# Counts that start at zero, a log table loaded at the head of the norm stages, and a gate moved one turn ahead

## The chip, the cores and the metric

The kernel runs on the 8 cores of one Trainium2 chip. Every core runs the same program on its own half of one sequence: core 2b takes the first 256 tokens of sequence b behind 256 zeroed ones, core 2b + 1 all 512 tokens, and each writes 256 tokens of output. No core talks to another. The metric is device time in microseconds of the slowest core, as the median of several runs. On each core five engines work from their own instruction streams: TensorE (PE, matmul), VectorE (DVE), ScalarE (ACT), GpSimd (POOL) and SyncE (SP, which issues the DMAs). They meet only at semaphores.

## The reference, cut to what matters

Two layers on x of 4 sequences x 512 tokens x 256 channels. Every sub-layer reads a layer norm of the residual x and adds its result to x.

```
x = x + memory(layernorm(x))        # layer 0: 16 heads of width 16
    q, k = l2norm(x Wq), l2norm(x Wk); v = ln(x Wv); xc = silu(conv4(x))
    m_t = sigmoid(xc gamma) m_{t-1} + sigmoid(xc ig) k v      # a scan over tokens
    out = ln(ln(m) q) sigmoid(xc og) Wo
x = x + moe(layernorm(x))           # h = attention on rmsnorm (16 heads of 128), causal softmax
    h = hid + attn(rmsnorm(hid)); out = h + top4of16_experts(rmsnorm(h)) + shared(rmsnorm(h))
x = x + delta(layernorm(x))         # layer 1: gated delta rule, 16 heads of 128
    q, k, v = silu(conv4(x W)); q, k = l2norm; beta = sigmoid; g = -exp(A) softplus(..)
    S = S exp(g); S = S + k (beta (v - k S)); o = q S / sqrt(128)
    out = rmsnorm(o) * o_norm_w * silu(x Wg + bg) @ Wo        # the gate of this change
x = x + down(silu(gate x) * up x)   # feed-forward, 1024 wide
```

## The kernel before, in words

Channels lie on the 128 partitions (two halves, KC = 2) and tokens on the free axis, so every product is a matmul of a weight block with a tile of up to 512 tokens. The program is a row of stages: ln0, memory, ln1, attention, rms2, experts, ln2, delta, ln3, feed-forward. Each stage is one block with a barrier over all engines at its end; there its semaphores are cleared and given back, and the next stage starts from the barrier. Inside a stage each engine's order is written out by hand, and every step waits on semaphores for what it reads and for the buffer that it overwrites.

**Counts.** A stage counts its steps with Tally objects (L120): a step of turn t waits until a count has reached a value. Steps that look back (turn t - 2, say) would ask for negative values in the first turns. For that each Tally is primed: at the head of a stage each engine adds AHEAD = 4 turns to every count that it gives (`prime`, L129), one semaphore instruction for each count, and every waited value is 4 turns higher. In the memory stage PE primes 14 counts, ACT 20, DVE 15 and POOL 1; in attention PE 5, ACT 6, POOL 4, DVE 5; in experts PE 3, ACT 5, POOL 2, DVE 3; in delta PE 13, ACT 23, DVE 16, POOL 10; in the feed-forward PE 3, ACT 2, DVE 1. The norm stages use plain semaphores.

**Norm stages** (L152) work on two token tiles. PE multiplies by a matrix of 1/256 (L202) for the means, DVE subtracts them (L241), ACT squares (L217), PE makes the variances (L208), ACT takes Ln and Exp of them (L222, L224), DVE scales (L249 or L253), and where the next stage wants it ACT and DVE split the result in two parts (L234, L265). ACT loads the table set that has Ln and Exp (L219) between the squares and the first Ln; rms2 has no means and starts with the squares. In the gaps PE runs fills, products of a spare tile that nobody reads (`fill`, L145): 4 after the means, 1 after the first variance, 14 after the second.

**The start** (L2160): SP issues six loads (x; five matrices in one load; small columns; vectors; two pieces of memory weights), waits for the first four, and ACT copies the matrices into the spare tile. Then the barrier opens ln0.

**The delta stage** (L1286) handles 16 heads as 8 pairs in a pipeline of 10 turns of 9 steps: part A (projections, convolutions) of pair i, part B (the triangular inverse, 7 levels) of pair i - 1, part C (the chunk recurrence and the output) of pair i - 2. Each engine runs the parts of a step in an order of its own (`turns`, L1427). Turn 8 holds B of the last pair and C of the pair before; turn 9 holds C of the last pair alone. In C, ACT makes silu of the gate in step 1 (L1820) with a table of its own, and loads the Ln/Exp table again in step 3 (`LOGS_NEXT`, L1781). In step 5 ACT makes the reciprocal root (L1845, L1847), DVE multiplies o by the weight and the root (L2011), POOL multiplies by the gate (L2100), and PE multiplies by Wo (L1666). In turn 9 PE also runs fills (`spare`, L1586): 1 after each product of the chain, 4 and 3 at two other places.

## Time and profile before

| | |
|---|---|
| median of 3 runs | 953.48 us (953.02 to 954.21) |
| the profiled execution | 956.53 us, its span on the slowest core (core 4) 954.8 us |
| spans of the 8 cores | 942.0 to 954.8 us |
| granted clock, mean of a core | 0.962 to 0.980 |
| PE busy | 865.4 us, 91% of the span |
| DVE, ACT, POOL busy | 612.8, 573.1, 516.5 us |
| fills in the norm stages | 95 (ln 76, rms2 19), 29.3 us busy |

How to read it: a busy PE is not a PE at its peak, since most of this kernel is a chain in which PE, DVE, ACT and POOL wait for one another; what an edit is worth is read in its own stage, from the wait that ends last there. The time is that of the slowest core, and the cores differ by 12.8 us though they do the same work. The granted clock is a mean over a stretch between two levels, 1.2 GHz (0.50) and 2.4 GHz (1.00).

### The profile page before, as it was taken

How to read it: one execution, taken by the hardware profiler on the slowest of the kernel's cores; microseconds unless marked ns; L12 is line 12 of the kernel's file. 1: busy time of each engine (PE TensorE's matmuls, PEld its weight loads, DVE VectorE, ACT ScalarE, POOL GpSimd, SP SyncE). 2: the span in 40 equal slices, each digit the busy share in tenths (PEclk: the TensorE clock that was granted, in tenths of full speed). 3: DMA queues.
4: the chain of work that ended last, by engine and by line, in shares of the span. 5: the costliest groups of instructions: out<-in, count | busy, mean ns of one | idle time of the engine just before them, and what ended most of it. 6: DMA issues, size and time to landing. Idle time of an engine off the chain costs nothing. (4 is left out here: it accounts for less than half of the span.)

```text
span 954.8 us, 16434 instructions; the slowest of 8 cores (942.0 to 954.8 us)
## 1 busy us (share of the span) xinstructions
PE 865.4 (91%) x4941; PEld 698.0 (73%) x4941; DVE 612.8 (64%) x1291; ACT 573.1 (60%) x1277; POOL 516.5 (54%) x754
## 2 busy tenths in 40 slices
PE   5976999999969999966899999999999999989878
PEld 3425777777747888743778888888888888879656
DVE  2643555555535988476879787887978888755221
ACT  2755555555536666467585866768686685845332
POOL 0012555555304766223978787787877778786100
PEclk9977999999988999997999999999999999999899
DMA  5201245121003322043100101010010100000000
GB/s 147 74 1 72 86 180 194 48 62 47 1 0 104 94 66 61 1 119 118 40 14 23 53 23 63 23 31 33 24 62 24 63 5 30 2 12 1 1 0 12
DMA packets 20134, 48.07 MB, mean 50 GB/s; under 512 B 4656, under 2 KB 7856, under 8 KB 19152
## 3 DMA queue, kind: packets, MB, share of 16 engines
q1 hardware_dynamic: 20048, 47.02, 15.5%
q8 instruction: 42, 0.69, 0.3%
q14 instruction: 44, 0.36, 0.1%
HBM read 46.68 MB, written 0.33 MB: 49 GB/s over the span
## 5 line engine op out<-in xcount | busy, mean ns | idle before, releaser
L2088 POOL TENSOR_TENSOR dl_kq<-dl_kq,dl_dec 128x256 f32<-128x256 f32 x112 | 81.6, 729 | 71.8 <-PE dl_k L1548 71.8
L1548 PE MATMUL dl_k<-dl_kq,dl_ks 128*128 128x128 f32 (+1 forms) x896 | 110.6, 275 | 2.9 <-POOL dl_ks L2091 2.0
L1548 PEld LDWEIGHTS dl_k<-dl_kq,dl_ks 128*128 128x128 f32 x896 | 106.4, 192 | 4.8 <-issue 2.7
L1513 PE MATMUL dl_a<-XN_part,dl_w_part 128*128 128x512 f32 (+2 forms) x384 | 83.7, 356 | 8.0 <-DVE dl_yq L1895 5.1
L804 POOL TENSOR_TENSOR att_prob<-att_prob,att_inv 128x128 f32<-128x128 f32 (+1 forms) x64 | 45.5, 720 | 66.6 <-DVE att_inv L833 66.6
L2091 POOL TENSOR_TENSOR dl_ks<-dl_ks,dl_dec 128x256 f32<-128x256 f32 x112 | 80.7, 721 | 0.0
L1802 ACT ACTIVATE dl_z<-dl_t 64x128 f32<-64x128 f32 x192 | 52.0, 271 | 36.3 <-PE dl_t L1574 32.7
L1513 PEld LDWEIGHTS dl_a<-XN_part,dl_w_part 128*128 128x128 f32 x384 | 59.3, 192 | 18.1 <-DVE dl_yq L1895 7.1
L1974 DVE TENSOR_TENSOR dl_tm<-dl_tm,dl_t 128x256 f32<-128x256 f32 x112 | 46.0, 415 | 38.0 <-PE dl_t L1583 36.4
L1166 POOL TENSOR_TENSOR moe_up_part<-moe_up,moe_up_part 128x512 fp32r<-128x512 f32 x25 | 35.9, 1440 | 57.1 <-ACT moe_up_part L1108 57.1
L1574 PEld LDWEIGHTS dl_t<-dl_tm,dl_mt 128*128 128x128 f32 x384 | 47.4, 190 | 21.0 <-issue 14.1
L1574 PE MATMUL dl_t<-dl_tm,dl_mt 128*128 128x128 f32 x384 | 53.6, 282 | 9.1 <-ACT dl_ts L1789 8.5
L592 PE MATMUL att_lin<-XN_part,att_qk_part 128*128 128x512 f32 x192 | 53.2, 416 | 6.5 <-POOL att_qk_part L784 6.5
L827 DVE CUSTOM_DVE_ANT_0 att_s<-att_s,causal 128x128 f32<-128x128 f32 (+1 forms) x64 | 31.8, 497 | 42.3 <-PE att_s L610 40.9
L1583 PEld LDWEIGHTS dl_t<-dl_z,dl_ts 128*128 128x128 f32 x384 | 49.7, 190 | 10.1 <-ACT dl_z L1802 6.1
L1583 PE MATMUL dl_t<-dl_z,dl_ts 128*128 128x128 f32 x384 | 56.1, 286 | 0.6 <-ACT dl_z L1802 0.6
L2089 POOL TENSOR_TENSOR dl_kq<-dl_kq,dl_dec 128x128 f32<-128x128 f32 x112 | 53.7, 480 | 0.0
L1789 ACT ACTIVATE dl_ts<-dl_t 128x256 f32<-128x256 f32 x96 | 31.7, 378 | 32.7 <-PE dl_t L1556 32.6
L592 PEld LDWEIGHTS att_lin<-XN_part,att_qk_part 128*128 128x128 f32 x192 | 36.5, 197 | 14.5 <-ACT att_qk_part L695 6.9
L728 ACT ACTIVATE att_prob<-att_s,att_negmax 128x128 f32<-128x128 f32 (+1 forms) x64 | 33.8, 528 | 22.1 <-PE att_t L619 16.0
L1953 DVE TENSOR_TENSOR dl_mt<-dl_k,dl_level_mask 128x256 f32<-128x256 f32 x96 | 40.4, 421 | 9.4 <-PE dl_k L1548 8.7
L852 DVE TENSOR_TENSOR HID<-HID,att_o_ps 128x512 f32<-128x512 f32 x32 | 22.0, 689 | 34.1 <-PE att_o_ps L640 34.1
(275 smaller groups left out, 2336.8 us busy)
## 6 DMA issues: line engine op xcount, KB each, us to landing
dw_proj<-in_delta_w SPq DMA_DIRECT2D x8, 1152.0 KB, 5.6
att_w<-in_attn_w SPq DMA_DIRECT2D x16, 512.0 KB, 4.5
moe_up<-in_ff_up SPq DMA_DIRECT2D x5, 1024.0 KB, 6.8
dl_beta<-beta_rows SPq DMA_DIRECT2D x16, 256.0 KB, 3.4
moe_down<-in_ff_down SPq DMA_DIRECT2D x5, 512.0 KB, 7.6
dw_out<-in_delta_w SPq DMA_DIRECT2D x8, 256.0 KB, 5.3
moe_share<-route_rows SPq DMA_DIRECT2D x8, 256.0 KB, 3.5
moe_up<-in_ff_up SPq DMA_DIRECT2D x1, 1280.0 KB, 7.6
```

What stands on the lines that cost most here:

```text
L592: mm = nc.tensor.matmul(out[:], weight, parts[x][:, c, :], start=w + x + c == 0, stop=(w, x) == PARTS[-1] and c == KC - 1)
L804: nc.gpsimd.tensor_tensor(part, part, inv[:, u % 2, i:i + 1].broadcast_to([P, (i + 1) * P]), ALU.mult).then_inc(normed.sem, 1)
L1513: mm = nc.tensor.matmul(out[:, 0:width], w_parts[w][:, b, (KC * m + c) * P:(KC * m + c + 1) * P], rhs(x, c), start=n == 0, stop=n == len(p ...
L1548: mm = nc.tensor.matmul(bank_k[b][:, c * CH:c * CH + reads * HALF], ks[p][:, at], second, start=True, stop=True)
L1574: mm = nc.tensor.matmul(bank_t[b][:, q * CH:(q + 1) * CH], seconds, firsts[:, q * per:(q + 1) * per], start=True, stop=True)
L1583: mm = nc.tensor.matmul(bank_t[b][:, q * CH:(q + 1) * CH], ts[:, b, q, :], both, start=True, stop=True)
L1802: nc.scalar.activation(chunks(z, b)[rows].rearrange("p (q two) h -> p q two h", two=2)[:, :, half, :], own, ACT.Copy, scale=-1.0).then_inc ...
L1953: nc.vector.tensor_tensor(part, both[:, :, 0], bcast(mask, 1, NC_), ALU.mult).then_inc(b_m.sem, 1)
L1974: nc.vector.tensor_tensor(part, part, got, ALU.add if l else ALU.subtract).then_inc(b_tm.sem, 1)
L2088: nc.gpsimd.tensor_tensor(halves_of(keys, 1), halves_of(keys, 1), bcast(d[:, :, 0], 2, half), ALU.mult).then_inc(b_kd.sem, 1)
L2089: nc.gpsimd.tensor_tensor(halves_of(queries, 1), halves_of(queries, 1), bcast(d[:, nb // 2:, 0], 2, half), ALU.mult).then_inc(b_qd.sem, 1)
L2091: nc.gpsimd.tensor_tensor(first, first, bcast(d[:, :, 1], 2, half), ALU.mult).then_inc(b_ks.sem, 1)
```

## The change

1. Counts start at zero: `prime` and its calls are gone from all stages, and a wait for a value below zero asks for zero.
2. The start waits for x, one matrix and the small columns; vectors and the other matrices are loaded behind them and awaited by SP in ln0's block. The spare tile is filled with ones by DVE instead of copied by ACT.
3. The fills of the norm stages become 1, 0 and 12 (from 4, 1 and 14).
4. In every norm stage ACT loads the Ln/Exp table first, ahead of the squares.
5. The last pair's gate silu is made in turn 8, step 5 (`SILU_LAST`), with a table load ahead of it and one of the Ln/Exp table behind it; the loads at L1820 in turn 9 and at L1781 in turn 9 go.
6. For the last pair POOL multiplies o by the gate as soon as o is there, into the gate's tile, and DVE's multiplication by weight and root comes last; PE waits for DVE.
7. In turn 9 the fills after three kinds of chain products become 2 (from 1).

```diff
-    def prime(self, eng):
-        eng.sem_inc(self.sem, AHEAD * self.per)
-
     def at(self, turn, n=None):
-        return self.sem, (AHEAD + turn) * self.per + (self.per if n is None else n)
+        return self.sem, max(0, turn * self.per + (self.per if n is None else n))
...
-def norm_stage(..., then=None, fills=(4, 1, 14)):
+def norm_stage(..., then=None, fills=(1, 0, 12), loading=None):
...
+        @block.sync
+        def _(sp):
+            if loading is not None:
+                sp.wait_ge(*loading)
...
         def _(act):
+            nc.scalar.preload_act_table_set(LN_EXP)
             for t in range(NT):
...
-            nc.scalar.preload_act_table_set(LN_EXP)
             for t in range(NT):
                 act.wait_ge(var_ready, t + 1)
...
-            for x in pe_gives:
-                x.prime(pe)
...
+    SILU_LAST = (5, 2)
...
                         mm.then_inc(c_rl.sem, 1)
-                        spare(i, 1)
+                        spare(i, 2)
...
-                    pe.wait_ge(*c_gate.at(i, b + 1))
+                    pe.wait_ge(*(c_gate if i < PAIRS - 1 else c_nrm).at(i, b + 1))
...
-                if (s, k) == LOGS_NEXT:
+                if (s, k) == LOGS_NEXT and i <= PAIRS:
...
+            def silu_gate(i, b):
+                act.wait_ge(*a_took.at(i, GT0 + b + 1))
+                act.wait_ge(*c_gate.at(i - 1, b + 1))
+                nc.scalar.activation(gate[:, b, :], gate_raw[i % 2][:, b, :], ACT.Silu).then_inc(c_gs.sem, 1)
...
-                if s == 1 and k < PB:
-                    act.wait_ge(*a_took.at(i, GT0 + k + 1))
-                    act.wait_ge(*c_gate.at(i - 1, k + 1))
-                    nc.scalar.activation(gate[:, k, :], gate_raw[i % 2][:, k, :], ACT.Silu).then_inc(c_gs.sem, 1)
+                if s == 1 and k < PB and i < PAIRS - 1:
+                    silu_gate(i, k)
+                if i == PAIRS - 2 and (s, k) == SILU_LAST:
+                    silu_gate(i + 1, 0)
+                    silu_gate(i + 1, 1)
+                    nc.scalar.preload_act_table_set(LN_EXP)
...
-                    nc.vector.scalar_tensor_tensor(o[:, b, :], o[:, b, :], w_on, onorm[:, b, :], ALU.mult, ALU.mult).then_inc(c_nrm.sem, 1)
+                    if i == PAIRS - 1:
+                        dve.wait_ge(*c_gate.at(i, b + 1))
+                        dve.wait_ge(*c_sq.at(i, b + 1))
+                    nc.vector.scalar_tensor_tensor(o[:, b, :], (o if i < PAIRS - 1 else gate)[:, b, :], w_on, onorm[:, b, :], ALU.mult, ALU.mult).then_inc(c_nrm.sem, 1)
...
-                    pool.wait_ge(*c_nrm.at(i, k + 1))
-                    nc.gpsimd.tensor_tensor(o[:, k, :], o[:, k, :], gate[:, k, :], ALU.mult).then_inc(c_gate.sem, 1)
+                    pool.wait_ge(*(c_nrm if i < PAIRS - 1 else c_o).at(i, k + 1 if i < PAIRS - 1 else None))
+                    nc.gpsimd.tensor_tensor((o if i < PAIRS - 1 else gate)[:, k, :], o[:, k, :], gate[:, k, :], ALU.mult).then_inc(c_gate.sem, 1)
...
-                        sp.dma_start(K.mats[:], dram["mats"][:]).then_inc(loaded, 16)
+                        sp.dma_start(K.mats[:, MEAN_C], dram["mats"][:, MEAN_C]).then_inc(loaded, 16)
                         sp.dma_start(K.small[:], dram["small"][:]).then_inc(loaded, 16)
-                        sp.dma_start(K.vec[:], dram["vec"][:]).then_inc(loaded, 16)
+                        sp.dma_start(K.vec[:], dram["vec"][:]).then_inc(others_in, 16)
+                        sp.dma_start(K.mats[:, EYE], dram["mats"][:, EYE]).then_inc(others_in, 16)
+                        sp.dma_start(K.mats[:, MEAN_C + 1:], dram["mats"][:, MEAN_C + 1:]).then_inc(others_in, 16)
...
-                        sp.wait_ge(loaded, 64)
-                    @block.scalar
-                    def _(act):
-                        act.wait_ge(loaded, 64)
-                        nc.scalar.activation(K.spare[:], K.mats[:, 0:T // P, :].rearrange("p m n -> p (m n)"), ACT.Copy).then_inc(spare_made, 1)
-                        act.wait_ge(spare_made, 1)
-                norm_stage(nc, "ln0", K, X, XN, True, EPS5)
+                        sp.wait_ge(loaded, 48)
+                    @block.vector
+                    def _(dve):
+                        nc.vector.memset(K.spare[:].bitcast(F32), 1.0).then_inc(spare_made, 1)
+                        dve.wait_ge(spare_made, 1)
+                norm_stage(nc, "ln0", K, X, XN, True, EPS5, loading=(others_in, 48))
```

Where the instructions stand, PE in ln0, before (ln_psm are the means, ln_psf the fills, ln_psv the variances):

```order
L202 MATMUL ln_psm<-X,mats 128x256 x4
L149 MATMUL ln_psf<-spare 128x512 x4
L208 MATMUL ln_psv<-ln_squares,mats 128x256 x2
L149 MATMUL ln_psf<-spare 128x512
L208 MATMUL ln_psv<-ln_squares,mats 128x256 x2
L149 MATMUL ln_psf<-spare 128x512 x14
L161 UNCONDITIONAL_BRANCH
```

and in the change:

```order
L201 MATMUL ln_psm<-X,mats 128x256 x4
L143 MATMUL ln_psf<-spare 128x512
L207 MATMUL ln_psv<-ln_squares,mats 128x256 x4
L143 MATMUL ln_psf<-spare 128x512 x12
L155 UNCONDITIONAL_BRANCH
```

Both variances now follow one fill, and the tail is 12 fills. The same holds in the other norm stages.

ACT in rms2, from the branch into the stage on, before:

```order
L212 UNCONDITIONAL_BRANCH
L217 ACTIVATE rms_squares<-HID 128x2x256 x2
L219 ACT_TABLE_LOAD
L222 ACTIVATE rms_logvar<-rms_psv,small 128x256
L224 ACTIVATE rms_rstd<-rms_logvar 128x256
L222 ACTIVATE rms_logvar<-rms_psv,small 128x256
L224 ACTIVATE rms_rstd<-rms_logvar 128x256
```

and in the change:

```order
L211 UNCONDITIONAL_BRANCH
L213 ACT_TABLE_LOAD
L217 ACTIVATE rms_squares<-HID 128x2x256 x2
L221 ACTIVATE rms_logvar<-rms_psv,small 128x256
L223 ACTIVATE rms_rstd<-rms_logvar 128x256
L221 ACTIVATE rms_logvar<-rms_psv,small 128x256
L223 ACTIVATE rms_rstd<-rms_logvar 128x256
```

The table load has moved ahead of the squares; in rms2 nothing else stands ahead of them.

ACT at the end of step 5 of delta's turn 8 (dl_onorm is the root of the pair before, dl_ts and dl_z are the last pair's inverse), before:

```order
L1802 ACTIVATE dl_z<-dl_t 64x2x64 x4
L1845 ACTIVATE dl_onorm<-dl_c,small 128x256
L1847 ACTIVATE dl_onorm<-dl_onorm 128x256
L1789 ACTIVATE dl_ts<-dl_t 128x256 x2
L1802 ACTIVATE dl_z<-dl_t 64x2x64 x4
```

and in the change:

```order
L1769 ACTIVATE dl_z<-dl_t 64x2x64 x4
L1819 ACTIVATE dl_onorm<-dl_c,small 128x256
L1821 ACTIVATE dl_onorm<-dl_onorm 128x256
L1775 ACT_TABLE_LOAD
L1775 ACTIVATE dl_gate<-dl_gate_raw 128x256 x2
L1794 ACT_TABLE_LOAD
L1756 ACTIVATE dl_ts<-dl_t 128x256 x2
L1769 ACTIVATE dl_z<-dl_t 64x2x64 x4
```

Two table loads and the last pair's two silus now stand ahead of the next dl_ts.

ACT at the start of turn 9 (dl_u is the first step of the last pair's recurrence), before:

```order
L1802 ACTIVATE dl_z<-dl_t 64x2x64 x4
L1810 ACTIVATE dl_kst<-dl_c 128x384 x2
L1816 ACTIVATE dl_tt<-dl_t 128x512 x2
L1820 ACT_TABLE_LOAD
L1820 ACTIVATE dl_gate<-dl_gate_raw 128x256 x2
L1830 ACTIVATE dl_u<-dl_c 128x256 x3
L1781 ACT_TABLE_LOAD
L1835 ACTIVATE dl_o<-dl_c 128x2x128
```

and in the change:

```order
L1769 ACTIVATE dl_z<-dl_t 64x2x64 x4
L1782 ACTIVATE dl_kst<-dl_c 128x384 x2
L1788 ACTIVATE dl_tt<-dl_t 128x512 x2
L1804 ACTIVATE dl_u<-dl_c 128x256 x3
L1809 ACTIVATE dl_o<-dl_c 128x2x128
```

The two loads and the silus are gone from the turn.

## Rows read from the trace of the kernel before

**Rows 1.** The cores view: span, mean granted TensorE clock.

```profile
core 0: 950.4 us, clock 0.969
...
core 4: 954.8 us, clock 0.962
```

**Rows 2.** DMA issues: KB each, us from issue to landing.

```profile
vec<-in_vec SPq DMA_DIRECT2D x1, 17.0 KB, 4.8
...
small<-in_small SPq DMA_DIRECT2D x1, 3.5 KB, 3.7
```

**Rows 3.** Timeline, first 20 us, core 4: start us, length, engine, line, [idle <-releaser].

```profile
6.99 0.63 ACT L2174 ACTIVATE spare<-mats 128x512 fp32r<-128x512 f32 x1 [4.97 <-DMA vec<-in_vec]
...
8.14 3.75 PE L202 MATMUL ln_psm<-X,mats 128*128 128x256 f32 x8 [8.14 <-PEq L2159]
...
11.33 2.27 PE L149 MATMUL ln_psf<-spare 128*128 128x512 f32 x4
...
15.60 3.53 PE L149 MATMUL ln_psf<-spare 128*128 128x512 f32 x14
```

**Rows 4.** Timeline, start of the memory stage, core 4.

```profile
19.97 0.33 SPq L2151 DMA_DIRECT2D causal<-in_causal  x1
...
21.41 0.69 DVE L459 TENSOR_REDUCE mem_w_sum<-memory_w 128x32 f32<-128x512 f32 x1 [3.76 <-issue]
...
22.16 6.54 PE L313 MATMUL mem_p<-XN,memory_w 128*128 128x512 f32 x8 [3.02 <-issue]
...
34.08 0.72 ACT L389 ACTIVATE mem_k_rs<-mem_k_rs,small 128x512 f32<-128x512 f32 x1
```

**Rows 5.** Timeline, the same stretch, core 7.

```profile
20.00 0.33 SPq L2151 DMA_DIRECT2D causal<-in_causal  x1
...
31.42 0.72 ACT L389 ACTIVATE mem_k_rs<-mem_k_rs,small 128x512 f32<-128x512 f32 x1
```

**Rows 6.** Windows 22.1:28.5, core 4: busy PE, PEld, DVE, ACT, POOL; clock; DMA.

```profile
22.10:28.50 6.40, 6.34 (x8) 2.72 (x9) 6.11 (x9) 2.51 (x3) 0.00 (x0) 0.54 1.04 281
```

**Rows 7.** The same window, core 7.

```profile
22.10:28.50 6.40, 6.32 (x15) 2.96 (x16) 6.12 (x10) 3.00 (x4) 0.00 (x0) 1.00 0.91 244
```

**Rows 8.** Timeline, norm stage ln1, core 4.

```profile
75.19 1.02 PE L208 MATMUL ln_psv<-ln_squares,mats 128*128 128x256 f32 x4
...
77.13 0.47 ACT L222 ACTIVATE ln_logvar<-ln_psv,small 128x256 f32<-128x256 f32 x1
```

**Rows 9.** Timeline, norm stage rms2, core 4.

```profile
280.81 0.47 ACT L222 ACTIVATE rms_logvar<-rms_psv,small 128x256 f32<-128x256 f32 x1 [1.25 <-PE rms_psv L208]
```

**Rows 10.** Timeline, start of the delta stage, core 4.

```profile
409.89 0.35 SPq L1444 DMA_DIRECT2D dl_level_mask<-in_level_mask  x1
...
411.53 1.98 ACT L1683 ACTIVATE dl_w_part<-dw_proj 128x512 fp32r<-128x512 f32 x4 [3.15 <-issue]
...
412.06 1.88 PE L1480 MATMUL dl_k<-XN,dw_b 128*16 128x512 f32 x4 [2.98 <-issue]
```

**Rows 11.** Timeline, delta turn 8, core 4.

```profile
879.38 0.38 ACT L1789 ACTIVATE dl_ts<-dl_t 128x256 f32<-128x256 f32 x1 [2.07 <-PE dl_t L1556]
```

**Rows 12.** Timeline, delta turn 9, core 4.

```profile
894.24 1.28 ACT L1820 ACT_TABLE_LOAD   x1
...
896.17 0.36 ACT L1830 ACTIVATE dl_u<-dl_c 128x256 f32<-128x256 f32 x1
```

**Rows 13.** Windows 898:908, core 4, columns as in rows 6.

```profile
898.00:908.00 10.00, 9.46 (x33) 6.92 (x34) 1.45 (x4) 2.05 (x3) 0.00 (x0) 0.52 0.01 2
```

**Rows 14.** Timeline, end of delta turn 9, core 4.

```profile
910.93 0.71 PE L1634 MATMUL dl_c<-dl_r,dl_tt 128*128 128x128 f32 x4 [0.28 <-DVE dl_r L1990]
...
916.70 0.82 DVE L2011 SCALAR_TENSOR_TENSOR dl_o<-dl_o,vec,dl_onorm 128x256 f32<-128x256 f32 x1 [0.32 <-ACT dl_onorm L1847]
...
917.67 0.72 POOL L2100 TENSOR_TENSOR dl_o<-dl_o,dl_gate 128x256 f32<-128x256 f32 x1 [0.43 <-DVE dl_o L2011]
```

**Rows 15.** Windows 929.2:950.2, core 4: the feed-forward stage.

```profile
929.20:950.20 21.00, 20.98 (x96) 17.86 (x96) 3.40 (x8) 6.92 (x17) 0.00 (x0) 1.00 0.00 1
```

44 lines of the change are left out of this document (4 added, 40 removed).

## The prediction

> **What bounds the kernel now.** I read the view of the cores first. The time is that of core 4, which ends last, with a span 4.4 us above core 0's and a lower mean clock [rows 1]. So two things count: work that every core waits for, and clock that core 4 loses. Next I read the DMA issues and the timeline, from the top, at each place the change touches. PE is busy for 91% of the span, but a chain through all engines sets most stages; so each edit is priced by the wait that ends last in its own stage, and the page's shares are left aside. The windows come last, for the clock.
>
> The reader should see four things. At the start nothing runs before the vectors land: ACT's copy follows them, and PE follows ACT [rows 2, 3]. At the start of the memory stage SP issues its first DMA, but DVE and PE begin 1.4 and 2.2 us later with no releaser shown ("issue") [rows 4]. In ln1 the variances are ready, and ACT's Ln comes almost a microsecond later [rows 8]. In delta's last turn, ACT loads two tables and makes two silus inside the chain [rows 12], and DVE and POOL multiply one after the other at its end [rows 14].
>
> **The change part by part**, in us, minus being a gain.
>
> *Start.* Now ACT waits for the vectors until 6.99 and copies for 0.63; PE begins at 8.14 [rows 3]. After the change the small columns are the last load awaited. They land 3.7 after their issue and the vectors 4.8 [rows 2], 1.1 sooner, and they are issued one DMA earlier, 0.33 by the length of such an issue [rows 4]. The copy's 0.63 goes too: 2.06, so −2.1. If x or the matrix lands as late as the vectors, only the copy goes, −0.6; if the smaller matrix load speeds the others by 0.5, −2.6. The two loads of memory weights are issued two DMAs later, under 1 us; they have ln0's 11 us to land in, and I cost that at nothing.
>
> *Fills of ln0.* The stage ends with PE's 14 fills, 3.53 long, 0.25 each [rows 3]. Two of these go and the one between the variances, 3 × 0.25 = 0.75, and the second variance no longer stands behind a fill: −1.0. The bounds are far apart. If PE's tail were not the end at all, its whole 3.53 would go. On the other side, the four fills after the means took 2.27, 0.57 each [rows 3], twice as long; with TensorE busy for 3 fills (1.7) less ahead of the tail, its 12 may still run so, 12 × 0.57 = 6.8 instead of 3.0, +2.8 to what I take. I take −1.0, by the row of the 14.
>
> *Increments.* In the memory stage, from SP's DMA at 19.97, DVE comes 1.44 later after 15 increments and PE 2.19 later after 14 [rows 4]: 96 and 156 ns for each. In delta ACT comes 1.64 later after 23 and PE 2.17 after 13 [rows 10]: 71 and 167 ns. The delay follows the count on three engines, with nothing else between the branch and the first instruction. So without them the engines start with SP. What is late next in the memory stage is DVE's convolution, and I take a little under its 1.44, −1.3 (bounds 0 and PE's 2.19). In delta PE's products are first in the chain, −2.0 (between ACT's 1.64 and PE's 2.17). In attention ACT's 6 increments at 0.071 set the start, −0.4; in the experts PE's 3 at 0.16 lie beside ACT's 5 at 0.07, −0.4; in the feed-forward PE is busy to the end [rows 15], so its 3 at 0.16 count whole, −0.45. Each could be nothing if the start is late for another reason; then their total of 4.55 goes.
>
> One page speaks against this. The Trainium skill ("Advanced Engine Details and Errata", section "DMA Bandwidth Details") puts a semaphore increment at about one cycle on this chip. By it 14 increments would take a few hundredths of a us and this item would be worth nothing; the rows above are what no such price explains, and I go by the rows.
>
> *Clock in the memory stage.* On core 4 the first 6.4 us run at a granted clock of 0.54, PE's eight products take 6.54 [rows 4, 6]; core 7 has 1.00 there with the same busy PE [rows 7]. From SP's DMA to the first Ln it is 34.08 − 19.97 = 14.11 on core 4 and 31.42 − 20.00 = 11.42 on core 7 [rows 4, 5]: 2.69 is what the half clock costs. PE stood still for 3.02 ahead of the stage [rows 4]; with 2.19 of increments gone 0.83 is left. I take it that core 4 keeps its clock, −2.7 on core 4 only; the bounds are 0 and −2.7.
>
> *Table load first.* In ln1 the variances are ready at 75.19 + 1.02 = 76.21, and Ln starts at 77.13 [rows 8], behind a table load of 1.28 like the one in rows 12: 0.92 exposed. The load moves under the wait for the means, −1.0 with the fill between the variances gone (bounds −0.9 and −1.2). ln2 has the same pattern, −1.0. In ln3 the tail of fills ends the stage as in ln0, −0.75 for three fills (0 to −1.3). In rms2 nothing precedes the squares, so the load now delays them by up to 1.28; but there Ln waited 1.25 for PE behind the load [rows 9], so the old load was hidden. The delay is 1.28 if the squares are first in the chain, 0 if the branch into the stage lets the load run early; I take about the middle, +0.5.
>
> *Silu moved.* In turn 9 the stretch from the load at 894.24 to `u` at 896.17 is 1.93: 1.28 of load, 0.65 of two silus [rows 12]. In turn 8 this and a second load come ahead of `ts`, 1.93 + 1.28 = 3.21, and `ts` waited 2.07 for PE [rows 11]: +1.2 is left over. ACT may have slack again later in that turn: −0.8 to +1.2, I take +1.2. In turn 9 PE has to make the product that `u` reads in any case, so of the 1.93 about half is exposed: −1.0. Sum +0.2. What is late next there is PE.
>
> *Gate.* At the end DVE multiplies from 916.70 for 0.82, then POOL from 917.67 for 0.72, to 918.39 [rows 14]. POOL's product moves under the root, and DVE's becomes the last: at its present length it ends at 917.52, −0.9. If the wait for POOL's semaphore (0.43) goes in part too, −1.2; I take −1.1.
>
> *Added fills.* Nine fills are added in turn 9's chain. At full clock one is 0.25 and the idle before the next product is 0.28 [rows 14], so they fit barely; at the half clock that core 4 has for 10 us there [rows 13] one takes 0.5 and pushes by about 0.2 each: 0 to +2, I take +0.3.
>
> **Sum.** −2.1 − 1.0 − 1.3 − 0.4 − 0.4 − 0.45 − 2.0 − 1.0 − 1.0 − 0.75 + 0.5 + 0.2 − 1.1 + 0.3 = −10.5 on every core, and −2.7 on core 4. Core 4's span becomes 954.8 − 13.2 = 941.6, core 0's 950.4 − 10.5 = 939.9 [rows 1]; core 4 stays the slowest. With the 1.73 between span and time that is 943.3 for the profiled execution of 956.53, −13.2. The median of the runs lies 3.05 below that execution: 953.48 − 13.2 = 940.3.
>
> **Rivals.**
> - *The increments are free.* The engines start late for another reason, and that part does nothing. 4.55 comes back, and the still time of 3.02 before the memory stage with it, so 2.7 of clock: 940.3 + 7.25 = 947.5. For it: the wait is labelled "issue" only. Against it: the delay grows with the count on each engine. Chance 0.08.
> - *Thinner fills drop the clock.* With 12 fills for 14 and one for four, TensorE comes into three stages (memory, attention, delta) cold. At 2.7 a stage [rows 4, 5] that is +8.1: 948.4. For it: core 4 has 0.54 after a gap behind 14 fills [rows 6]. Against it: the gap shrinks by more than the fills do. Chance 0.10. The Trainium skill ("TensorE: Matmul & The Clock Gate", section "Part 1: The HAM clock gate") has half rate as the state from which activity brings the engine up; the fills of 0.57 ahead of those of 0.25 in ln0 agree with it [rows 3].
> - *The tail's clock returns as well.* Denser fills keep the full clock where core 4 had 0.52 for 10 us with PE busy for 9.46 [rows 13]. 9.46 × 0.48 = 4.5 could return, of which fills, that nobody waits for, are about half: 2.3, and 938.0. For it: the fills of this very turn are doubled. Against it: PE shows busy there already, and the clock fell all the same. Chance 0.13.
> - *Slower: the feed-forward falls to half clock.* There PE is busy for 20.98 of 21.00 us at 1.00 [rows 15]; at half rate it takes 21 more. This is slower than before only if it costs over 13.2, so if more than 13.2 / 21, or 63%, of the stage runs so. For it: the stage is entered behind two fills less. Against it: a stage with PE always busy should keep the clock, and full rate holds there now. 953.5 − 13.2 + 21 = 961.3, chance 0.02.
>
> **How the numbers follow.** Forecast 0.62, rivals 0.33 together, and 0.05 for a mixture that I do not see. The forecast's own range is 937 to 945, from its bounds: start ±1, rms2 and silu ±1, the clock of core 4 up to +2.7. The range that should hold 8 in 10 reaches to the tail's rival below and towards the first two above, 935.5 to 947.0. A measurement of this kernel tells about 0.2%, 1.9 us, from no change: faster means below 951.6, which all but the last rival give. Faster 0.95, the same 0.03, slower 0.02.
>
> **What the changed profile would show.** PE's first product at about 6.0. First instructions of DVE, ACT and PE within 0.3 of SP's DMA in memory and delta; if 1.4 to 2.2 remain, the increments were free. Granted clock 1.00 on core 4 in the first 6 us of the memory stage, and the first Ln 11.4 behind SP. Ln directly behind the variances in ln1 and ln2; Ln later in rms2. In turn 8 `ts` behind a table load instead of PE; in turn 9 `u` 1 us sooner. PE's last products released by DVE. The forecast is wrong if the slowest core loses clock in a stage where core 4 lost none before, or if the chain of a stage hangs on what I took for hidden.

## The result, and the profile after

The changed kernel takes 936.93 us (936.1 to 937.41 over 4 runs), against 953.48 before; its ratio to the kernel before is 0.9825, with a 95% interval of 0.9805 to 0.9844. Run again beside the experiments it took 937.39 us, ratio 0.9836 (0.9819 to 0.9853). The forecast was 940.3 with a range of 935.5 to 947.0. So the direction and the range held, and the gain was larger than forecast: 16.5 us instead of 13.2. Some runs of these kernels, up to 1027 us, fall into a slower state in which cores of one die or both show a lower clock; times and ratios here leave them out, so that e3 below has one run and f1 two.

The cores view of the changed kernel, which answers to [rows 1]:

```profile
core 2: 935.1 us, clock 0.975
...
core 4: 930.6 us, clock 0.981
```

Core 4, the slowest before, is now among the fastest; core 2 ends last. Which core ends last changes from one execution to the next: in the 18 executions of the kernel before whose spans were compared, core 4 was last in 6 and six other cores shared the remaining 12. And it was not core 4 alone that gained. A table shows where, in us: the mean over the eight cores, read from each core's timeline between landmarks (the first DMA that SP issues in a stage, the last addition to the residual at its end; a change is the difference of the rounded values).

| stretch | before | after | change | counts back (e1) | counts alone (e7) |
|---|---|---|---|---|---|
| to PE's first product | 8.2 | 5.8 | −2.4 | 6.0 | 8.1 |
| ln0 | 11.1 | 10.0 | −1.1 | 9.9 | 11.1 |
| memory | 48.2 | 45.1 | −3.1 | 47.8 | 46.0 |
| ln1 | 14.6 | 13.6 | −1.0 | 13.6 | 14.6 |
| attention | 189.6 | 188.3 | −1.3 | 188.4 | 188.3 |
| rms2 | 10.2 | 11.3 | +1.1 | 11.2 | 9.6 |
| experts | 111.3 | 109.4 | −1.9 | 110.8 | 109.6 |
| ln2 | 11.9 | 10.5 | −1.4 | 11.1 | 11.6 |
| delta, to the last inverse product | 481.9 | 480.8 | −1.1 | 483.6 | 479.2 |
| delta, the last turn | 26.1 | 22.2 | −3.9 | 22.2 | 25.4 |
| ln3, to the feed-forward's first product | 9.5 | 9.4 | −0.1 | 9.5 | 9.1 |
| feed-forward | 25.6 | 25.7 | +0.1 | 28.2 | 25.8 |

The start and ln0 on core 4, in the timeline after, against [rows 3] (columns: start us, length, engine, line, operation, [idle <-releaser]):

```profile
0.92 0.48 DVE L2148 MEMSET spare<- 128x512 f32 x1 [0.92 <-PEq L2300]
...
5.76 3.75 PE L201 MATMUL ln_psm<-X,mats 128*128 128x256 f32 x8 [5.76 <-PEq L2132]
...
8.95 0.99 PE L143 MATMUL ln_psf<-spare 128*128 128x512 f32 x1
...
11.90 3.10 PE L143 MATMUL ln_psf<-spare 128*128 128x512 f32 x12
```

DVE has made the spare tile at 1.4, PE starts at 5.76 instead of 8.14, and the tail of fills is 3.10 long. The fill ahead of the variances is shown at 0.99, where a lone fill at full clock is shown at 0.58 (ln1 of the same core), so at half rate; but the 12 behind them run at 0.25 to 0.26 each, so the upper bound of the prediction (12 fills of 0.57) did not come. The start of the memory stage, against [rows 4] and [rows 5], and its window, against [rows 6] (busy PE, PEld, DVE, ACT, POOL; clock; DMA):

```profile
15.83 0.33 SPq L2124 DMA_DIRECT2D causal<-in_causal  x1
...
15.87 0.69 DVE L450 TENSOR_REDUCE mem_w_sum<-memory_w 128x32 f32<-128x512 f32 x1 [1.94 <-PEq L114]
15.88 3.67 PE L312 MATMUL mem_p<-XN,memory_w 128*128 128x512 f32 x8 [0.88 <-PEq L114]
...
25.87 0.72 ACT L384 ACTIVATE mem_k_rs<-mem_k_rs,small 128x512 f32<-128x512 f32 x1
```

```profile
15.80:22.20 6.40, 6.33 (x15) 2.96 (x16) 6.08 (x10) 3.00 (x4) 0.00 (x0) 1.00 0.84 216
```

DVE and PE now begin 0.04 and 0.05 behind SP. The clock is 1.00, the first eight products take 3.67 instead of 6.54, and the first Ln comes 25.87 − 15.83 = 10.04 behind SP: 1.38 less than core 7's 11.42 before, 4.07 less than core 4's 14.11. Core 4 was not alone in this: over the first 8 us behind SP's DMA the granted clock was 0.57 on it and 0.79 on four more cores before, and is 1.00 on all eight now. The start of the delta stage, against [rows 10], shows the same: ACT and PE at 0.08 and 0.04 behind SP.

```profile
392.29 0.36 SPq L1415 DMA_DIRECT2D dl_level_mask<-in_level_mask  x1
...
392.33 1.88 PE L1449 MATMUL dl_k<-XN,dw_b 128*16 128x512 f32 x4 [1.16 <-PEq L114]
392.37 1.98 ACT L1650 ACTIVATE dl_w_part<-dw_proj 128x512 fp32r<-128x512 f32 x4 [1.60 <-PEq L114]
```

ln1 in the timeline of core 4, against [rows 8]:

```profile
64.48 2.00 PE L207 MATMUL ln_psv<-ln_squares,mats 128*128 128x256 f32 x8 [0.34 <-ACT ln_squares L217]
...
65.65 0.47 ACT L221 ACTIVATE ln_logvar<-ln_psv,small 128x256 f32<-128x256 f32 x1 [0.36 <-PE ln_psv L207]
```

Ln comes 1.17 into the eight variance products: the four of the first tile take half of their 2.00, so it starts 0.17 behind them, where it was 0.92 late before. rms2 in the same timeline, against [rows 9]:

```profile
263.75 1.28 ACT L213 ACT_TABLE_LOAD   x1 [5.09 <-PEq L114]
...
263.79 0.77 PE L143 MATMUL rms_psf<-spare 128*128 128x512 f32 x1 [1.65 <-PEq L114]
265.05 1.15 ACT L217 ACTIVATE rms_squares<-HID 128x512 f32<-128x512 f32 x2
...
265.73 3.78 PE L207 MATMUL rms_psv<-rms_squares,mats 128*128 128x256 f32 x8 [1.17 <-ACT rms_squares L217]
267.84 0.47 ACT L221 ACTIVATE rms_logvar<-rms_psv,small 128x256 f32<-128x256 f32 x1 [1.64 <-PE rms_psv L207]
```

Here the load stands ahead of the squares for its whole 1.28, PE waits 1.17 for them behind its one fill, and the eight variance products take 3.78, about twice ln1's 2.00. Turn 8 of delta on the same core, where the gate's silu now is, against [rows 11]:

```profile
857.09 1.28 ACT L1775 ACT_TABLE_LOAD   x1
...
858.39 0.72 ACT L1775 ACTIVATE dl_gate<-dl_gate_raw 128x256 f32<-128x256 f32 x2
...
859.13 1.28 ACT L1794 ACT_TABLE_LOAD   x1
...
860.42 0.66 ACT L1756 ACTIVATE dl_ts<-dl_t 128x256 f32<-128x256 f32 x2
...
860.95 1.13 PE L1543 MATMUL dl_t<-dl_tm,dl_mt 128*128 128x128 f32 x8 [0.75 <-ACT dl_ts L1756]
```

The `ts` pair no longer waits for PE; PE waits 0.75 for `ts`. From the last root of the step, 876.89 before and 856.66 now, to PE's next product on `ts` it is 4.29 instead of 3.38. Turn 9, against [rows 12 to 14]: first PE's product on `u` in the kernel before and in the changed one, then the changed chain's window, then its end:

```profile
896.58 0.71 PE L1643 MATMUL dl_c<-dl_u,dl_kst 128*128 128x128 f32 x4 [1.23 <-ACT dl_u L1830]
```

```profile
876.36 0.71 PE L1612 MATMUL dl_c<-dl_u,dl_kst 128*128 128x128 f32 x4
```

```profile
876.40:886.40 10.00, 8.79 (x49) 6.00 (x50) 2.55 (x8) 1.15 (x3) 0.00 (x0) 1.00 0.00 0
```

```profile
892.97 1.99 PE L1635 MATMUL dl_c<-dl_o,dw_out 128*128 128x256 f32 x8 [0.18 <-DVE dl_o L1986]
893.24 0.48 DVE L1986 SCALAR_TENSOR_TENSOR dl_o<-dl_gate,vec,dl_onorm 128x256 f32<-128x256 f32 x1 [0.33 <-ACT dl_onorm L1821]
```

There is no load and no silu ahead of `u`, PE follows without an idle, and the clock of the chain is 1.00 instead of 0.52. From the product that `u` reads to the last product on Wo the turn took 919.58 − 894.44 = 25.14 on core 4 and takes 894.96 − 875.20 = 19.76 now. These 5.4 are: 1.0 where the load and the silus stood, 3.25 between the first product on `u` and the last state product (13.13 to 9.88, the half clock), 0.9 for the gate, and 0.3 of shorter last products. PE's products on Wo are now released by DVE.

### The profile page after: what moved, and what is told of

It is laid out like the page before. It is cut to its first block and busy times, and to the rows that moved or that the text cites. A ratio compares the mean times of both kernels' runs of the same rounds, so it can differ in the third digit from the quotient of the medians.

```text
span 935.1 us, 16245 instructions; the slowest of 8 cores (930.2 to 935.1 us)
## 1 busy us (share of the span) xinstructions
PE 851.4 (91%) x4920; PEld 687.4 (74%) x4920; DVE 612.4 (65%) x1292; ACT 570.7 (61%) x1275; POOL 516.4 (55%) x754
## 5 line engine op out<-in xcount | busy, mean ns | idle before, releaser
L1543 PEld LDWEIGHTS dl_t<-dl_tm,dl_mt 128*128 128x128 f32 x384 | 47.3, 190 | 22.1 <-issue 14.1
L1552 PEld LDWEIGHTS dl_t<-dl_z,dl_ts 128*128 128x128 f32 x384 | 49.7, 190 | 10.1 <-ACT dl_z L1769 6.1
L715 ACT ACTIVATE att_prob<-att_s,att_negmax 128x128 f32<-128x128 f32 (+1 forms) x64 | 33.7, 527 | 22.2 <-PE att_t L608 16.3
```

What stands on the lines that cost most here:

```text
L1543: mm = nc.tensor.matmul(bank_t[b][:, q * CH:(q + 1) * CH], seconds, firsts[:, q * per:(q + 1) * per], start=True, stop=True)
L1552: mm = nc.tensor.matmul(bank_t[b][:, q * CH:(q + 1) * CH], ts[:, b, q, :], both, start=True, stop=True)
```

## The experiments

Each kernel ran beside the kernel before on the same chip, which there took 953.3 to 953.8 us. Times are medians, and differences in us are against the 937.4 of the first experiment. The changed kernel's own ratio there, 0.9836 (0.9819 to 0.9853), is the one to hold against the other ratios. One interval alone is 1.6 us or more to each side, so differences below about 2.5 us are not told by the time; there the rows tell.

**The changed kernel again.**

> The changed kernel itself, unaltered, so that the others of this call have it on the same chip: 936 to 938.

937.4 us. Its stages agree with those of the table within 1.0, so that much is what one profile differs from another.

**Counts put back (e1).**

```diff
+    def prime(self, eng):
+        eng.sem_inc(self.sem, AHEAD * self.per)
...
-        return self.sem, max(0, turn * self.per + (self.per if n is None else n))
+        return self.sem, (AHEAD + turn) * self.per + (self.per if n is None else n)
```

> The changed kernel with the counts' increments put back at the head of each stage (and the waited values four turns higher). Theory A, an increment holds its engine for 70 to 170 ns: in the memory and delta stages DVE, ACT and PE begin 1.4 to 2.2 us behind SP's DMA again, sum 4 us at full clock (1.3 memory, 0.4 attention, 0.4 experts, 0.45 feed-forward, 1.6 delta), and some cores begin the memory stage at half clock, up to 2.7 more: 936.9 + 4 to 6.7 = 941 to 943.6. Theory B, the increments cost nothing and the earlier start has another cause: 936.9 within 0.6, first instructions beside SP's DMA as in the changed kernel.

945.6 us, ratio 0.9915 (0.9897 to 0.9933): 8.2 slower than the changed kernel, 7.5 by the two ratios. The start of its memory stage in the timeline of core 6:

```profile
16.17 0.33 SPq L2167 DMA_DIRECT2D causal<-in_causal  x1
...
17.60 0.69 DVE L464 TENSOR_REDUCE mem_w_sum<-memory_w 128x32 f32<-128x512 f32 x1 [3.31 <-issue]
...
18.36 6.61 PE L318 MATMUL mem_p<-XN,memory_w 128*128 128x512 f32 x8 [3.02 <-issue]
```

DVE is 1.43 and PE 2.19 behind SP again, PE stands still for 3.02, and on this core the eight products take 6.61. That is theory A to the hundredth: the delay comes and goes with the increments, although nothing else was touched. It does so in the smaller stages too: ACT's first instruction in attention stands 0.48 behind SP's first DMA before, 0.08 in the changed kernel and 0.48 here, PE's in the experts 0.49, 0.04 and 0.49, each alike on all eight cores. The clock at the head of the memory stage follows as well: over its first 8 us it is below 1.00 on four cores here, as on five before, and 1.00 on every core of each kernel of this document that has no increments. The size goes beyond A's 4 to 6.7. The table says where: memory +2.7 and delta +2.8 are A's two main stages, attention +0.1, experts +1.4 and ln2 +0.6 hardly differ from what two profiles of the changed kernel differ by (experts 1.0, ln2 0.8); but the feed-forward is 2.5 longer. Its first and its last 5 us on core 0 (columns as above) have a lower clock:

```profile
921.00:926.00 5.00, 5.00 (x21) 4.24 (x20) 0.00 (x0) 1.75 (x5) 0.00 (x0) 0.81 0.00 0
936.00:941.00 5.00, 4.45 (x17) 3.38 (x16) 1.78 (x5) 0.00 (x0) 0.00 (x0) 0.81 0.00 0
```

It is 0.81 throughout, with PE busy for all of the first 5.00 us: neither 0.50 nor 1.00, but a third value that the profile of the kernel before never shows. Six of the eight cores have it in that profile (0.85 to 0.86 as the mean over the first 21 us of the stage), all others of the runs compared here 1.00, save two cores of one kernel below. So in that execution some 2.5 is not the increments' own delay; whether the other executions had it is not shown.

**Counts at zero alone (e7).** The kernel before, with only the first of the seven edits:

```diff
-    def prime(self, eng):
-        eng.sem_inc(self.sem, AHEAD * self.per)
...
-        return self.sem, (AHEAD + turn) * self.per + (self.per if n is None else n)
+        return self.sem, max(0, turn * self.per + (self.per if n is None else n))
```

> The kernel before with the counts started at zero and nothing else of the change. By the run that put the increments back (946.2, 9.3 more than the changed kernel), the part is worth more than the 4.5 of full-clock delays. Theory A, the delays and the clock of the memory stage only: 953.5 less 4.2 to 7 = 946.5 to 949. Theory B, PE's shorter stand-still ahead of each stage also keeps the clock in the stages that follow (experts, feed-forward): minus 8 to 10, 943.5 to 945.5.

945.1 us, ratio 0.9917 (0.9899 to 0.9934): 8.2 faster than the kernel before, half of the whole gain, with the feed-forward at full clock. The table shows it in memory (−2.2), delta (−2.7), attention (−1.3) and experts (−1.7), which is theory B by the time. But the experiment above had the counts back and attention at 188.4, so the 1.3 is more than the increments' 0.40 at its head: five cores of the kernel before have 190.3 to 190.4 there and three 188.3. The clock at the head of the stage tells the two apart. Here are its first 8 us in the kernel before, on core 4 (190.3) and on core 1 (188.3):

```profile
85.20:93.20 8.00, 6.20 (x18) 5.07 (x19) 0.00 (x0) 3.44 (x9) 4.88 (x7) 0.53 0.58 215
```

```profile
81.00:89.00 8.00, 6.19 (x28) 5.22 (x28) 0.14 (x1) 3.81 (x10) 4.86 (x7) 0.70 0.82 185
```

In the thirteen other profiles of this document, 104 cores in all, four have 189.7 to 190.1, with 0.53 to 0.58 over these 8 us; the rest have 0.61 or more and at most 188.8. What lets the clock come up later on some cores is open.

**One fill instead of two in turn 9 (e2)**, at all three places.

```diff
-                        spare(i, 2)
+                        spare(i, 1)
```

> The changed kernel with one fill instead of two behind the products of delta's last turn. Theory A, the added fills are what keeps the clock up in that turn: the clock falls to about 0.5 for some 8 us again, and the stretch between the first and the last product of the chain, 9.9 now, goes back towards 13.1: plus 1 to 3.3, 938 to 940. Theory B, the clock fell in the kernel before because PE stood idle for 1.23 us behind ACT's table load, and that is gone with the load: 936.9 within 0.6, clock 1.00 in the turn, the chain's steps unchanged because the fills fit beside DVE and ACT.

938.0 us, ratio 0.9835 (0.9817 to 0.9854). The last turn is 22.2 on every core, as with two fills. PE's first product on `u` in that turn on core 4, and the window:

```profile
876.38 0.71 PE L1612 MATMUL dl_c<-dl_u,dl_kst 128*128 128x128 f32 x4 [0.24 <-ACT dl_u L1804]
```

```profile
876.40:886.40 10.00, 7.39 (x43) 5.33 (x44) 2.54 (x8) 1.15 (x3) 0.00 (x0) 1.00 0.00 0
```

PE is idle between all steps, busy for 7.39 of 10 us, and the clock is 1.00. The doubled fills are not needed once the silu has left the turn: theory B.

**Silu and its loads back in turn 9, two fills (e5).**

```diff
-                if (s, k) == LOGS_NEXT and i <= PAIRS:
+                if (s, k) == LOGS_NEXT:
...
-                if s == 1 and k < PB and i < PAIRS - 1:
+                if s == 1 and k < PB:
                     silu_gate(i, k)
-                if i == PAIRS - 2 and (s, k) == SILU_LAST:
-                    silu_gate(i + 1, 0)
-                    silu_gate(i + 1, 1)
-                    nc.scalar.preload_act_table_set(LN_EXP)
```

> The changed kernel with the last pair's gate silus and their two table loads back in delta's turn 9, its fills doubled as they are now. Theory B of the run before (the idle of PE behind ACT's load let the clock fall): PE stands idle for some 1.0 us ahead of the first state product, the clock falls to 0.5 for some 8 us on most cores, and the tail from the last inverse product to the end of delta is 22.2 + 1.0 + 3 = 26, less 1.0 in turn 8: plus 2.5 to 3.5, 939.5 to 940.5. Theory C, two fills are enough to hold the clock whatever stands still: the tail grows by 1.0 and turn 8 gives 1.0 back: 936.9 within 0.6.

937.5 us, ratio 0.9842 (0.9818 to 0.9866): no change. The last turn is 23.2 instead of 22.2, and delta ahead of it 479.6 instead of 480.8. PE's row on core 4 and the window:

```profile
876.27 0.71 PE L1612 MATMUL dl_c<-dl_u,dl_kst 128*128 128x128 f32 x4 [1.00 <-ACT dl_u L1800]
```

```profile
876.30:886.30 10.00, 8.80 (x49) 6.00 (x50) 2.55 (x8) 2.44 (x4) 0.00 (x0) 1.00 0.00 0
```

PE stands still for 1.00 and the clock stays. So theory B of this run falls and C holds: with either of the two edits the clock stays at 1.00 in that turn, on all eight cores of both runs. It fell where both were missing, in the kernel before and in the one with the counts alone, which lack the new gate and the other edits too; the changed kernel without just these two was not run. The kernel with the counts alone shows it on core 3:

```profile
885.11 0.71 PE L1606 MATMUL dl_c<-dl_u,dl_kst 128*128 128x128 f32 x4 [1.23 <-ACT dl_u L1791]
...
887.85 1.22 PE L1597 MATMUL dl_c<-dl_r,dl_tt 128*128 128x128 f32 x4
```

```profile
886.40:896.40 10.00, 9.46 (x32) 6.92 (x33) 1.45 (x4) 2.05 (x3) 0.00 (x0) 0.52 0.00 0
```

With an idle of 1.23 ahead of the chain and one fill between its steps the products take 1.22 instead of 0.71. It is at the margin: in the same profile four other cores keep 1.00 throughout that turn, two have 0.93 over it, and one falls like core 3. The gate's part can be read here as well: on cores that keep the clock the turn is 24.3 with the old gate (e7) and 23.2 with the new one (e5), both with the silu in turn 9, so the gate is worth 1.1.

**The second load of turn 8 one step later (e6).**

```diff
+    LOGS_LAST = (6, 2)
...
                     silu_gate(i + 1, 1)
+                if i == PAIRS - 2 and (s, k) == LOGS_LAST:
                     nc.scalar.preload_act_table_set(LN_EXP)
```

> The changed kernel with the load of the Ln/Exp table behind the moved silus put one step later, in turn 8's step 6 behind dl_z, where ACT waits 2.8 us for PE. Theory A, the two loads in a row are what delays dl_ts by 1.0 us, and the later load is hidden: minus 1.0, 935.9. Theory B, the delay of dl_ts is made up later in the turn: 936.9 within 0.4.

935.2 us, ratio 0.981 (0.9793 to 0.9827). ACT in turn 8 on core 4:

```profile
859.19 0.39 ACT L1757 ACTIVATE dl_ts<-dl_t 128x256 f32<-128x256 f32 x1
...
861.91 1.28 ACT L1796 ACT_TABLE_LOAD   x1
...
864.70 0.66 ACT L1757 ACTIVATE dl_ts<-dl_t 128x256 f32<-128x256 f32 x2 [1.50 <-PE dl_t L1526]
```

`ts` follows the silus at once, and the next `ts` still waits 1.50 for PE behind the moved load: it is hidden. Delta ahead of its last turn is 479.9, 0.9 less, theory A. The time fell by 2.2, more than this; ln3 accounts for another 1.0, as it is 8.4 on all cores here and 8.4 or 10.0 in the changed kernel. That is no accident of one profile: in the three kernels with the later load (this one, f1 and f4) all 24 cores have 8.3 to 8.4 in ln3, while in the two profiles of the changed kernel 8 of 16 cores have 9.9 or more. How the load reaches ln3 is not shown.

**Fills back at 4, 1 and 14 (e4).**

```diff
-def norm_stage(..., fills=(1, 0, 12), loading=None):
+def norm_stage(..., fills=(4, 1, 14), loading=None):
```

> The changed kernel with the fills of the norm stages back at 4, 1 and 14. Theory A, as in the prediction: the tail of fills and the fill between the variances end each stage later by 0.75 to 1.0, five stages: plus 3.8 to 5, 940.7 to 942. Theory B, the thinner fills cost elsewhere as much as they save: the variances of rms2 and the starts of the next stages run at half rate behind them, so with the old fills rms2 is no longer and the next stages begin at full clock: 936.9 within 1.5, or below.

941.1 us, ratio 0.9863 (0.9846 to 0.9881): 3.7 slower (2.6 by the ratios), theory A. ln0 is 11.6 instead of 10.0, memory 46.1 instead of 45.1, ln2 10.5 instead of 10.1 on cores that keep the clock in it; rms2 is the same 11.3. The four fills of ln0 and its tail, on core 4:

```profile
9.11 2.27 PE L143 MATMUL ln_psf<-spare 128*128 128x512 f32 x4
...
13.13 3.57 PE L143 MATMUL ln_psf<-spare 128*128 128x512 f32 x14
```

The tail begins 13.13 − 5.92 = 7.21 behind PE's first product (5.92) where it is 11.90 − 5.76 = 6.14 in the changed kernel, and is 0.47 longer: 1.5, as the stage shows.

**Table load behind the squares again (f2).**

```diff
-            nc.scalar.preload_act_table_set(LN_EXP)
             for t in range(NT):
                 if centred:
...
             for t in range(NT):
+                if t == 0:
+                    nc.scalar.preload_act_table_set(LN_EXP)
                 act.wait_ge(var_ready, t + 1)
```

> The changed kernel with the table load back behind the squares in all five norm stages (fills as changed). Theory A, as in the prediction: ln1 and ln2 are 0.9 to 1.0 longer each, ln3 up to 0.9, ln0 0.9 (its load is also behind the squares), and rms2 0.9 to 1.3 shorter: plus 1.8 to 2.5, 939 to 940. Theory B, the load was hidden by the variances, whose products are at half rate behind the thin fills: ln1 and ln2 unchanged, rms2 shorter: 936 to 937.

938.6 us, ratio 0.9845 (0.9818 to 0.9872). The time alone is unclear, the stages are not: ln1 14.6 instead of 13.6, ln2 11.0 or 12.5 by cores instead of 10.1 or 11.1 to 11.8, ln0 9.8 instead of 10.0, ln3 8.3 or 9.9 where it was 8.4 or 10.0, and rms2 9.7 instead of 11.3. ln1 on core 4:

```profile
65.46 1.28 ACT L220 ACT_TABLE_LOAD   x1
...
66.76 0.48 ACT L222 ACTIVATE ln_logvar<-ln_psv,small 128x256 f32<-128x256 f32 x1
```

The load ends at 66.74 and Ln starts then, though the first variances were there at about 65.6. So A is right for ln1, ln2 and rms2; in ln0 and ln3 the load was hidden, which A had wrong for ln0 and left possible for ln3.

**No load in rms2 (e3).** Attention uses only the table that rms2 wants, so it is still in place.

```diff
-            nc.scalar.preload_act_table_set(LN_EXP)
+            if centred:
+                nc.scalar.preload_act_table_set(LN_EXP)
```

> The changed kernel without any table load in rms2 (the Ln/Exp table is still there from attention, which uses no other). Theory A, the load at the head delays the squares and all that follows by its whole 1.28: rms2 is 1.3 shorter, 935.6. Theory B, PE's variances at half rate set the stage, whatever comes ahead: 936.9 within 0.6 (the squares start 1.3 earlier, but PE's last fill ends less than 0.4 earlier).

939.0 us in one run, in whose profile the feed-forward of two cores, 6 and 7, falls to the 0.81 seen in e1 (a mean of 0.86): the time decides nothing. In the rows rms2 is 10.0 on the mean instead of 11.3, so B falls: the load cost what it lasted.

**Both single edits, e3's and e6's (f1), and with them four fills in rms2 (f4).**

```diff
-                norm_stage(nc, "rms2", K, HID, XN, False, EPS6, V_LN2, parts=parts)
+                norm_stage(nc, "rms2", K, HID, XN, False, EPS6, V_LN2, parts=parts, fills=(4, 0, 12))
```

> The changed kernel with both single edits at once: no table load in rms2, and the Ln/Exp table behind the moved silus loaded one step later. Theory A, the two are in different stages and add up: 937.4 less 0.9 (rms2) less 2.2 (measured for the later load alone) = 934.3. Theory B, what each gives is lost again to the slowest core's clock: 935 to 936.

> As the run with both edits, and in rms2 four fills instead of one ahead of the variances. Theory A, the variances of rms2 run at half rate (3.8 for 8 products where 2.0 is the time at full rate) because only one fill stands ahead of them; with four they run at full rate on most cores: rms2 1.0 to 1.8 shorter than in that run, 0.9 to 1.7 off its time, 932.6 to 933.4. Theory B, the four fills at half rate (0.5 each) hold the variances up by as much as they speed them: same as that run within 0.5.

f1 took 933.9 us, ratio 0.9791 (0.9759 to 0.9824); f4 934.6 us, 0.9805 (0.978 to 0.9829). Both lie about 3 below the changed kernel, though both intervals still overlap its. f4's variances in rms2, on core 2 and on core 4:

```profile
264.57 1.89 PE L207 MATMUL rms_psv<-rms_squares,mats 128*128 128x256 f32 x8
```

```profile
265.82 2.77 PE L207 MATMUL rms_psv<-rms_squares,mats 128*128 128x256 f32 x8
```

They are faster than the 3.78 behind one fill, fully so only on core 2, but stand behind fills that take up to 2.05. rms2 is 10.0 on the mean in f4 and 10.3 in f1, but the experts are 110.2 and 109.2. Rms2 and experts together are 120.2 and 119.5, 121.5 in the kernel before, 120.7 after, 119.2 in e7. In e7 the exchange is plain: four cores have 8.9 in rms2 and 110.2 in the experts, three have 10.1 to 10.2 and 108.7 to 109.0. What rms2 gains by a clock kept is there lost behind it. f4's theory B is the nearer one, and f1's A holds by the time.

**The start as before (f3).**

```diff
-                        sp.dma_start(K.mats[:, MEAN_C], dram["mats"][:, MEAN_C]).then_inc(loaded, 16)
+                        sp.dma_start(K.mats[:], dram["mats"][:]).then_inc(loaded, 16)
...
-                        sp.wait_ge(loaded, 48)
+                        sp.wait_ge(loaded, 64)
...
+                        nc.scalar.activation(K.spare[:], K.mats[:, 0:T // P, :]..., ACT.Copy)
```

> The changed kernel with the start as before: all four loads awaited, the spare tile copied by ACT. Theory A, as in the prediction: PE's first product at 8.1 instead of 5.8, nothing given back: 937.4 + 2.1 to 2.3 = 939.6. Theory B, PE's first product comes 2.3 later but its clock comes up earlier against it, or the memory weights are there earlier: 937.4 + 1 or less.

939.3 us, ratio 0.9847 (0.9825 to 0.9869), 1.9 slower (1.0 by the ratios, inside the intervals). PE's first product is at 8.1 on the mean, and no later stage gives anything back, theory A:

```profile
6.79 0.63 ACT L2147 ACTIVATE spare<-mats 128x512 fp32r<-128x512 f32 x1 [4.76 <-DMA vec<-in_vec]
...
7.93 3.56 PE L201 MATMUL ln_psm<-X,mats 128*128 128x256 f32 x8 [7.93 <-PEq L2132]
```

## Why the prediction was right, and where it was not

By its own steps, per core, as the table's means and the runs show them:

- *Start*, −2.1: measured −2.3 to −2.4 by the traces, 1.9 by f3's time. Right. (The issues at the start lie 0.47 apart, where the 0.33 came from another stage's row.)
- *Fills of ln0*, −1.0: −1.1. Right there. Undoing all fills costs 3.7 where the forecast had about 1.9 (ln0, ln3 and the fill between the variances in ln1 and ln2): that term was about half of what the time shows, since ln0 (1.5) and the stage behind it (1.0) gained too.
- *Increments*: the mechanism is shown, by rows that come and go with them. In the memory stage −1.38 by core 7's and core 4's Ln, against −1.3. In delta the changed kernel has −1.1 with 1.0 of moved silu in it, so −2.1 against −2.0, and e7 −2.7. In attention and the experts the engines start 0.40 and 0.45 sooner, as the two terms of −0.4 say; that the stages gained 1.3 and 1.9 is more than that, and with the counts back attention is only 0.1 to 0.3 longer.
- The forecast set the Trainium skill ("Advanced Engine Details and Errata", section "DMA Bandwidth Details": about one cycle for an increment) against this item. That line stands among figures of the DMA engines, so it did not speak against the item: the rows here are of instructions that an engine itself runs. 14 of them on PE were 2.19 between SP's first DMA and PE's first product, and 0.05 is left without them.
- *Clock in the memory stage*, −2.7 on core 4: that core has 1.00 and 10.04 to its first Ln, as its two terms give (14.11 − 2.7 − 1.3 = 10.1; the 11.4 among the signs leaves the 1.3 out). But the forecast gave it to core 4 alone, where four more cores had lost clock there, and took core 4 for the slowest as such, where it was the last in 6 of 18 executions. And it stopped at the first 6 us. At the end of the stage the clock of the same core came up too, from 0.68 to 0.89 over the last 16 us, in the windows view of the kernel before and then of the changed one:

```profile
54.60:70.60 16.00, 11.54 (x17) 3.88 (x15) 6.48 (x9) 8.28 (x11) 0.50 (x1) 0.68 0.00 0
```

```profile
44.10:60.10 16.00, 11.53 (x22) 3.84 (x20) 7.99 (x11) 10.52 (x15) 1.38 (x2) 0.89 0.01 2
```

- *Table load first*: ln1 −1.0 as forecast; ln2 −1.4 against −1.0. ln3 and the increments of the feed-forward were to give −0.75 and −0.45, and the two stretches together gave nothing. Two rows of the changed kernel, of core 0 and of core 4, say why:

```profile
900.05 1.16 PE L207 MATMUL ln_psv<-ln_squares,mats 128*128 128x128 f32 x8 [0.36 <-ACT ln_squares L217]
```

```profile
898.40 2.06 PE L207 MATMUL ln_psv<-ln_squares,mats 128*128 128x128 f32 x8 [0.36 <-ACT ln_squares L217]
```

On five cores the variances behind the single fill run at half rate, and ln3 is 9.9 to 10.1 there and 8.4 on the others. This is the second rival in small: in ln3, where all eight cores keep 1.00 with the old fills (e4), and not at the three stage starts that it named. Nor is it the fills alone, since e6 has the thin ones and keeps 1.00 there too.
- *rms2*, +0.5: +1.1. The load's bound was 1.28, and the forecast took less than half of it where the row gave no reason to: the squares are first in that chain, and e3 shows the load's whole 1.3 in the stage. Without it rms2 is 10.0 against 10.2 before, so the thinner fills, with the variances at half rate behind them, gave 0.2.
- *Silu moved*, +0.2: +0.9 to +1.2 in turn 8 and −1.0 in turn 9, nothing in the time (e5). Right in both halves.
- The Trainium skill ("ScalarE: Activation LUTs", section "What ACT_TABLE_LOAD costs") gives about 1.28 for a load and 1.38 of drain on top, 2.66 together. In turn 8 the load takes 1.28 from 857.09, and the silu starts at 858.39, 0.02 behind it. No drain is seen on ACT there, and the measured row decides.
- *Gate*, −1.1: 1.1 by e7 and e5 on cores with full clock. Right.
- *Added fills*, +0.3: nothing. They fit beside DVE and ACT, as the 0.28 of idle had allowed.
- *The tail's clock returns as well*, a rival with a chance of 0.13 and a price of 2.3: it came, and was worth 3.25 on core 4. But the rival named the denser fills as the cause, and e2 shows the same 1.00 without them. The table's last turn is −3.9 where the forecast's terms (1.0, 1.1, less 0.3) were −1.8.

So the step that failed is the treatment of the clock. The forecast let it come back in one place on one core and left all other windows at half clock as they were. It came back on most cores in several places: a core's span times (1 − its mean clock), the clock time lost, falls from 25 us to 19 to 21 in the mean over cores and executions. Stage by stage, from the profile before to the profile after and as the mean of eight cores, it goes from 3.8 to 2.1 in memory, 3.9 to 2.6 in attention, 2.8 to 0.6 in the experts and 2.8 to nothing in the last turn, and up from 2.0 to 3.2 in rms2 and from nothing to 1.1 in ln3 (e0's profile, of the same kernel as the latter: 2.1, 2.5, 1.3, nothing, 3.4 and 0.6).

Per core the forecast was −10.5 and the mean of the profiled spans moved by −15.9, from 948.1 to 932.2. The misses are memory −1.8, the last turn −2.1, experts −1.5, attention −0.9 and ln2, start, ln0 and delta together −1.0, against ln3 with the feed-forward's increments +1.2 and rms2 +0.6, which is 5.5 of 5.4 with the rounding. But for rms2, where the load explains it, they stand where the lost clock time changed, and have about its size. In the median time, where the forecast had 2.7 more for the clock of the slowest core, the difference is 3.3. That the time stayed within the range is so in part luck: the terms for rms2 and ln3 missed the other way, and the 2.7, meant for one core, stood in for some of the clock that most cores got back.

The rivals: that increments are free is excluded. A half clock in the feed-forward did not come; it is at 1.00 on all cores of the changed kernel. But the argument against it, that a stage with PE always busy keeps its clock, does not hold: in e1 and e3 the stage falls to 0.81 on some cores with PE busy throughout, and the reason is open.

What stays open: what lets the clock fall or stay up on one core and not on another, in attention and ln3 above all, and what of the experts' 1.9 is due to which edit. The single undos (counts 8.2, fills 3.7, start 1.9, table load 1.2) and the gate's 1.1 make 16.1, about the whole gain; but each is uncertain by some two us (by the ratios the four undos are 7.5, 2.6, 1.0 and 0.9), and the clock of the last turn is in none of them, since either of two edits holds it. That the sum comes out is no proof.

## What to carry to other kernels

Look at what each engine does between a barrier and its first instruction: semaphore instructions that the profile does not count as busy cost PE 0.16 us apiece here, and at the head of the memory stage four or five of eight cores had a lower clock with them, none without. A load at the head of a stage is free only where something else is waited for there; in rms2, with nothing ahead of the squares, it cost its whole length, and was not even needed. When two edits guard the same clock, as the moved silu and the doubled fills do here, undoing each alone shows nothing (938.0 and 937.5 against 937.4). And before a loss is booked to one core, see whether that core is the slow one in other executions too.

## What the hardware showed that was not expected

- One semaphore increment at the head of a stage took 0.07 us on ACT, 0.10 on DVE and 0.16 on PE (23 in 1.64, 15 in 1.44, 14 in 2.19).
- In a chain with PE idle for a quarter of the time (busy 7.39 of 10) the clock stayed at 1.00, and with PE busy 9.46 of 10 it was at 0.52: ahead of the second PE had stood idle for 1.23, ahead of the first for 0.24, with single fills in both; and the products at half rate themselves make PE look busy.
- A shorter stage does not always keep what it gains when the clock is in play: in e7 the experts were 110.2 on the cores where rms2 took 8.9 and 108.7 to 109.0 where it took 10.1 to 10.2, but for core 3, which was slow in both. In the kernel before the two went together: the two cores with 8.9 in rms2 had 110.4 behind it, those with 10.4 to 10.6 had 111.7 to 111.8.
- The granted clock has a third value beside 0.50 and 1.00: 0.81 for 21 to 24 us of the feed-forward, on six cores in e1 and on two in e3.
